# An attention and mixture-of-experts block on one Trainium2 core: which score banks the values and the transposed result borrow

## The chip, the cores and the metric

The kernel runs on one core of a Trainium2 chip. The metric is the device time of one execution in microseconds (us). The kernel before takes 1802.38 us, the median of three runs (1798.22 to 1803.74).

## The reference, cut to what matters

The block has two halves, and both are computed for 32 sequences of 256 tokens with 128 features. The first half is attention with 16 heads of width 64, behind a layer norm, a modulation and an RMS norm. The second half is a mixture of experts on the same tokens. Only the attention half is touched by the change.

```
h = layernorm(x) * (1 + ca) + sa
normed = h * rsqrt(mean(h * h) + eps)
q, k, v = normed @ W_qkv.T + b_qkv          # 16 heads of 64
scores = q @ k.T, masked above the diagonal
attn = softmax(scores, axis=-2)             # over the queries
x = x + ga * ((attn @ v) @ W_o.T + b_o)
...
x = x + gb * experts(layernorm(x) * (1 + cb) + sb)
```

## The kernel before, in words

**The order of the work.** Each engine has its own instruction stream, written out by hand, and the streams meet in counting semaphores. The attention loop runs over 32 sequences `b`. A sequence has eight pairs of heads, and a step `u` (0 to 3) takes two pairs, `g` and `g + 1`. So the attention has 128 steps. The first two and the last two sequences stand outside a hardware loop, and the loop body holds two sequences, an even and an odd one. The expert half follows the attention and has its own functions.

**What TensorE does in a step** (the function `sequence` from line 999). It computes the scores of pair `g`, then of pair `g + 1` (`scores`, line 939, its matmuls on L949). It then multiplies the exponentials of the step before with its scaled values (`attend`, line 954, L964), first pair and second pair. It projects queries and keys of the next step's two pairs (`project`, line 933, through the helper `three`, L325 to L327). Then comes a piece that depends on the step: a quarter of the values (`values`, line 927) in steps 0 and 1, two quarters for the next sequence in step 3, and in step 2 the transposes of the next sequence's normalized input (`transpose_normed`, line 921, L924). In step 1 the previous sequence's attention result is transposed as well (`transpose_att`, line 980, L983). Last comes the output projection of the step before (`project_out`, line 969).

**The banks.** PSUM (the memory that TensorE writes) has eight banks here. `pS[0]` to `pS[3]` take the scores: pair `g` has `pS[0]` and `pS[1]`, pair `g + 1` has `pS[2]` and `pS[3]`. `pZ` takes the attended values, `pO` the output projection, and `pQ[0]` and `pQ[1]` the queries and keys. There is no bank of their own for the values, the transposed result and the transposed input. They borrow a score bank after VectorE has masked the scores out of it, and they must be read out before the next scores are written there.

**What the other engines do in a step.** VectorE (`sequence` from line 1224) first takes the reciprocals for the step before's second pair (`sums`, L1200). These wait for ScalarE's exponentials of that pair. Then it masks the scores of both pairs and takes their minima (`mask_and_min`, L1209, a custom operation with an accumulator read after each, four tiles for a pair). After that come the reciprocals of pair `g`, the low part of the attended values (`z_low`, L1195), parts of the next sequence's norm, and the borrowed banks: `value_rows` (L1191) adds the bias and writes the values to SBUF, `residual` (L1216) adds the transposed result to `x`. In step 3 it begins the norm of the sequence after next.

ScalarE takes the exponentials of pair `g` as soon as the first mask is there (L1096), then `z_high` (L1108), then queries and keys of the next step's pairs (L1086 and L1087, twice), then the exponentials of pair `g + 1`. In step 2 the high part of the transposed input (`normed_hi`, L1082) stands between the two pairs of queries and keys. In step 1 the attention result of the sequence before (`att_out`, L1103) comes first. GpSimd scales the values by the reciprocals (`scale_v`, L816) and does a part of the norm. SyncE loads one row of modulation for each sequence and issues no other transfer in the steady part of the attention.

**The waits around the change.** Semaphore `s_masked` counts masked heads: `g * 2 + 2` means that pair `g` is out of its banks, `g * 2 + 4` that pair `g + 1` is too. `v_done` counts the value quarters that are read out, and `x_added` the residuals. Ahead of each step's first scores TensorE waits for `v_done`, in step 2 for `x_added` too:

```
if u or not is_first(b):
    pe.wait_ge(v_done, b * 4 + (2, 3, 4, 4)[u])
if u == 2 and not is_first(b):
    pe.wait_ge(x_added, b)
scores(pe, g, 2 * u)
```

Behind them on TensorE's queue stands everything of the step. Inside `scores` there are waits for the queries and keys (`qk_done`) and for the masks of the step before.

Of the kernel before, what the change touches and what calls it, by code (L numbers as in the profile page):

```python
# [22 lines left out]
def adaln_block_kernel(nc, x, W_qkv, b_qkv, W_o, b_o, gate_w, gate_bias, w_gate, w_up, w_down,  # L23
# [24 lines left out]
    with ExitStack() as ctx:  # L48
# [150 lines left out]
        s_masked = sem("s_masked")  # L199
# [93 lines left out]
        def is_first(b):  # L293
            return isinstance(b, int) and b == 0
# [632 lines left out]
        def values(pe, b, par, chunk, bank):  # L927
            half, k = chunk // 2, chunk % 2
            toks = slice(k * P, (k + 1) * P)
            cols = slice(half * 512, (half + 1) * 512)  # L930
            three(pe, bank[:], nT_hi[:, par, toks], nT_lo[:, par, toks], wv_hi[:, cols], wv_lo[:, cols]).then_inc(v_ps, 1)
# [7 lines left out]
        def scores(pe, g, j):  # L939

            pe.wait_ge(qk_done, g + 1)
            if not (isinstance(g, int) and g < 2):
                pe.wait_ge(s_masked, g * 2 - 2)
            for k in range(KT):
                keys = slice(k * P, (k + 1) * P)
                cols = slice(0, S) if k == 0 else slice(S, SW)
                for h in range(2):
                    r = slice(h * DH, (h + 1) * DH)
                    ins = pe.matmul(pS[j % 2 * 2 + h][:, cols], qk_sb[r, j % 2, 1, keys], qk_sb[r, j % 2, 0, k * P:S],  # L949
                                    start=True, stop=True)  # L950
                    if k == KT - 1:
                        ins.then_inc(s_ps, 1)
# [27 lines left out]
        def transpose_att(pe, b, bank):  # L980
            pe.wait_ge(att_done, b + 1)
            for k in range(KT):
                ins = pe.transpose(bank[:, k * P:(k + 1) * P], attT[:, k * P:(k + 1) * P], ident[:])  # L983
            ins.then_inc(attT_ps, 1)

        @block.tensor
        def _(pe):
            prologue_pe(pe)
            transpose_normed(pe, 0)
            pe.wait_ge(nT_hi_done, 1)  # L990
            pe.wait_ge(nT_lo_done, 1)
            project(pe, 0, 0, 0)
            project(pe, 1, 0, 1)
            pe.wait_ge(qk_done, 1)
            values(pe, 0, 0, 0, pQ[0])
            pe.wait_ge(qk_done, 2)
            values(pe, 0, 0, 1, pQ[1])

            def sequence(b, par):
                g0 = b * PAIRS  # L1000
                for u in range(QUADS):
                    q = b * QUADS + u
                    g = g0 + 2 * u
                    if u or not is_first(b):
                        pe.wait_ge(v_done, b * 4 + (2, 3, 4, 4)[u])
                    if u == 2 and not is_first(b):
                        pe.wait_ge(x_added, b)
                    scores(pe, g, 2 * u)
                    if u == 3 and not is_last(b):
                        pe.wait_ge(nT_hi_done, b + 2)  # L1010
                        pe.wait_ge(nT_lo_done, b + 2)
                    elif u == 0 and is_first(b):
                        pe.wait_ge(nT_lo_done, 1)
                    scores(pe, g + 1, 2 * u + 1)
                    if u:
                        attend(pe, q - 1, u - 1)
                    elif not is_first(b):
                        attend(pe, q - 1, QUADS - 1)

                    if u == 0:  # L1020
                        if is_first(b):
                            pe.wait_ge(v_done, 2)
                        project(pe, 2, par, 0)
                        project(pe, 3, par, 1)
                        pe.wait_ge(s_masked, g * 2 + 2)
                        values(pe, b, par, 2, pS[0])
                    elif u == 1:
                        project(pe, 4, par, 1)
                        project(pe, 5, par, 0)
                        pe.wait_ge(s_masked, g * 2 + 2)  # L1030
                        if not is_first(b):
                            transpose_att(pe, b - 1, pS[1])
                        values(pe, b, par, 3, pS[0])
                    elif u == 2:
                        project(pe, 6, par, 1)
                        project(pe, 7, par, 0)
                        if is_last(b):
                            pe.wait_ge(qk_done, g0 + 7)
                            input_transposes(pe, 0)
                        else:  # L1040
                            pe.wait_ge(s_masked, g * 2 + 4)
                            transpose_normed(pe, b + 1)
                    elif not is_last(b):
                        project(pe, 0, 1 - par, 0)
                        project(pe, 1, 1 - par, 1)
                        pe.wait_ge(s_masked, g * 2 + 2)
                        values(pe, b + 1, 1 - par, 0, pS[0])
                        values(pe, b + 1, 1 - par, 1, pS[1])
                    else:
                        logits(pe, 0, 0)  # L1050

                    if u:
                        project_out(pe, q - 1, u - 1, b)
                    elif not is_first(b):
                        project_out(pe, q - 1, QUADS - 1, b - 1)

            each_sequence(pe, sequence)
            attend(pe, NB * QUADS - 1, QUADS - 1)
            project_out(pe, NB * QUADS - 1, QUADS - 1, last_b)
            pe.wait_ge(qk_done, NB * PAIRS)  # L1060
            transpose_att(pe, last_b, pQ[0])
            ffn_tensor(pe)
# [89 lines left out]
        def _(dve):  # L1152
# [60 lines left out]
            def residual(b, bank):  # L1213
                dve.wait_ge(attT_ps, b + 1)
                t = x_all[:, bass.ds(b * KT, KT), :]
                dve.tensor_tensor(t, bank[:, 0:S].rearrange("p (k d) -> p k d", k=KT), t, ALU.add).then_inc(x_added, 1)  # L1216
# [12 lines left out]
            def sequence(b, par):  # L1229
                for u in range(QUADS):  # L1230
                    q = b * QUADS + u
                    g = b * PAIRS + 2 * u
                    if u:
                        sums(g - 1, 2 * u - 1)
                    elif not is_first(b):
                        sums(g - 1, PAIRS - 1)
                    mask_and_min(g, 2 * u)
                    mask_and_min(g + 1, 2 * u + 1)
                    sums(g, 2 * u)
                    if u or not is_first(b):  # L1240
                        z_low(q - 1)
                    if u == 2 and not is_last(b):
                        normed_lo(b + 1, 1 - par)
                    if u < 2 and not is_last(b):
                        norm(b + 1, 1 - par, u + 1)
                    if u == 0:
                        value_rows(b, par, 2, pS[0])
                    if u == 1:
                        if not is_first(b):
                            residual(b - 1, pS[1])  # L1250
                        value_rows(b, par, 3, pS[0])
                    if u == 3:
                        if not is_last(b):
                            value_rows(b + 1, 1 - par, 0, pS[0])
                            value_rows(b + 1, 1 - par, 1, pS[1])
                        if is_first(b):
                            dve.wait_ge(x_loaded[0], 16)
                        if isinstance(b, int) and b == 1:
                            dve.wait_ge(x_loaded[1], 16)
                            dve.wait_ge(x_loaded[2], 16)  # L1260
                        if not (isinstance(b, int) and b >= NB - 2):
                            norm(b + 2, par, 0)
                    if is_first(b) and u == 2:
                        gates(dve, then)
                    if is_last(b):
                        if u == 0:
                            dve.wait_ge(raw_lo, RAW_LOTS * PIECES)
                            dve.wait_ge(x_added, SPC)
                            layer_norm(dve, 0, 0)
                            layer_norm(dve, 0, 1)  # L1270
                        if u == 1:
                            layer_norm(dve, 0, 2)
                            layer_norm(dve, 0, 3)
                        if u == 2:
                            input_out(dve, 0)
# [37 lines left out]
```

## Time and profile before

| what | value |
|---|---|
| median of three runs | 1802.38 us |
| the profiled execution's own time | 1801.29 us |
| its span, first to last instruction | 1799.6 us |
| TensorE matmul busy | 1703.9 us (95% of the span) |
| VectorE busy | 1261.0 us (70%) |
| ScalarE busy | 1031.6 us (57%) |
| GpSimd busy | 327.8 us (18%) |
| scores on TensorE (L949), first and last start | 30.4 us and 895.9 us |

The profiled execution is one run, so its own time and not the median is what durations from the trace add up to. The attention fills the stretch up to about 896 us, and the experts fill the rest. The shares of busy time are averages over both halves. A row of the timeline has the start in us from the span's beginning, the duration in us, the engine, the line, the operation, its output and inputs and its shape, and in brackets the idle time of the engine before it with what ended it. "issue" there means that no semaphore update that the profile shows ended the idle time.

### The profile page before, as it was taken

The numbers are of one execution on the slowest core, as the hardware profiler recorded it, in microseconds if no ns is written. First come the engines' busy times: TensorE is split into PE (matmuls) and PEld (weight loads), VectorE is DVE, ScalarE is ACT, GpSimd is POOL, SyncE is SP. The second block draws the span as 40 slices with busy tenths as digits, with TensorE's granted clock in tenths as the row PEclk, the third lists the DMA queues.
The fourth block names the chain that finished last, engine by engine and source line by source line (L and its number), as shares of the span: only waits on it lengthen the run. The fifth ranks groups of instructions, "written<-read, shape, count | busy, mean of one in ns | idle before, by whom it ended". The sixth has DMA issues, their size and how long they took to land.

```text
span 1799.6 us, 36215 instructions
## 1 busy us (share of the span) xinstructions
PE 1703.9 (95%) x10356; PEld 1286.5 (71%) x10356; DVE 1261.0 (70%) x4923; ACT 1031.6 (57%) x3227; POOL 327.8 (18%) x483
## 2 busy tenths in 40 slices
PE   6789999999999999999989999999999999999998
PEld 4677777777777777777756666666666666666665
DVE  4566766776677676677667777777777777767774
ACT  4788888888888888888823333323333233333232
POOL 4432332333332332332200000000000000000000
PEclk9899999999999999999989999999999999999999
DMA  8100000000000000000000000000000000000000
GB/s 208 49 5 6 6 5 3 6 6 3 6 6 3 6 6 3 6 6 1 2 0 6 1 7 7 7 6 1 6 6 7 6 7 0 6 7 6 6 1 12
DMA packets 26058, 19.98 MB, mean 11 GB/s; under 512 B 6752, under 2 KB 23296, under 8 KB 25984
## 3 DMA queue, kind: packets, MB, share of 16 engines
q1 hardware_dynamic: 25984, 19.20, 4.0%
q14 instruction: 53, 0.43, 0.1%
q8 instruction: 21, 0.34, 0.1%
HBM read 14.97 MB, written 4.23 MB: 11 GB/s over the span
## 4 chain that ended last, share of the span: by engine, by line
PE 58%; ACT 20%; issue 13%; DVE 6%; POOL 1%; DMA 0%; DVEq 0%; SPq 0%; ACTq 0%; POOLq 0%
PE bank L514 16%; ACT s_sb L1096 14%; PE bank L325 11%; PE bank L327 11%; PE bank L326 10%; PE bank L508 4%; ACT qk_sb L1087 3%; PE bank L964 2%; DVE s_sb L1209 2%; ACT qk_sb L1086 2%; PE bank L949 1%; ACT zT_hi L1108 1%; POOL vn L816 1%; DVE v_sb L1191 1%; DVE rz L1200 1%
## 5 line engine op out<-in xcount | busy, mean ns | idle before, releaser
L1096 ACT ACTIVATE s_sb<-s_sb,smin 128x256 f32<-128x256 f32 (+1 forms) x1024 | 453.1, 450 | 107.5 <-DVE smin L1209 107.5
L562 ACT ACTIVATE act_sb<-bank 128x512 f32<-128x512 f32 x336 | 200.6, 597 | 547.0 <-PE bank L327 546.8
L325 PE MATMUL bank<-hT_hi,wgu_hi 128*128 128x512 f32 x672 | 379.5, 565 | 4.9 <-DVE x_all L1216 4.9
L594 DVE TENSOR_TENSOR prod_sb<-bank,act_sb 128x512 f32<-128x512 f32 x336 | 231.2, 688 | 170.4 <-PE bank L327 124.1
L514 PE MATMUL bank<-hid,wd 128*128 128x512 f32 x672 | 342.8, 591 | 0.0
L1209 DVE CUSTOM_DVE_ANT_0 s_sb<-bank,causal 128x256 f32<-128x256 f32 (+1 forms) x1024 | 295.1, 353 | 7.5 <-issue 6.5
L327 PE MATMUL bank<-hT_hi,wgu_lo 128*128 128x512 f32 x672 | 267.4, 398 | 0.0
L326 PE MATMUL bank<-hT_lo,wgu_hi 128*128 128x512 f32 x672 | 265.0, 394 | 0.0
L604 DVE TENSOR_TENSOR hid<-bank,prod_sb 128x512 f32<-128x512 f32 x320 | 219.8, 687 | 44.1 <-PE bank L514 34.4
L816 POOL TENSOR_TENSOR vn<-v_sb,rz 128x256 f32<-128x256 f32 x256 | 156.8, 613 | 497.5 <-DVE rz L1200 497.5
L964 PE MATMUL bank<-s_sb,vn 128*64 128x256 f32 (+1 forms) x2048 | 204.5, 336 | 34.0 <-POOL vn L816 30.9
L949 PE MATMUL bank<-qk_sb 64*128 64x256 f32 (+1 forms) x2048 | 202.2, 336 | 33.2 <-DVE v_sb L1191 32.5
L949 PEld LDWEIGHTS bank<-qk_sb 64*128 64x128 f32 x2048 | 168.4, 187 | 66.6 <-issue 48.0
L1096 ACT ACTIVATION_READ_ACCUMULATOR s_sb<-s_sb,smin 128x1 f32 x1024 | 199.6, 195 | 0.0
L964 PEld LDWEIGHTS bank<-s_sb,vn 128*64 128x64 f32 x2048 | 127.6, 137 | 95.2 <-POOL vn L816 24.8
L325 PEld LDWEIGHTS bank<-hT_hi,wgu_hi 128*128 128x128 f32 x672 | 127.0, 189 | 86.0 <-issue 62.1
L326 PEld LDWEIGHTS bank<-hT_lo,wgu_hi 128*128 128x128 f32 x672 | 127.1, 189 | 82.4 <-issue 65.4
L1200 DVE RECIPROCAL rz<-zsum 128x4 f32<-128x4 f32 x256 | 45.6, 178 | 171.4 <-ACT s_sb L1096 171.1
L325 PE MATMUL bank<-nT_hi,wqk_hi 128*128 128x256 f32 x512 | 159.2, 311 | 1.1 <-DVE nT_lo L1183 1.1
L327 PEld LDWEIGHTS bank<-hT_hi,wgu_lo 128*128 128x128 f32 x672 | 126.8, 189 | 30.5
L514 PEld LDWEIGHTS bank<-hid,wd 128*128 128x128 f32 x672 | 126.2, 190 | 29.8 <-issue 1.4
L326 PE MATMUL bank<-nT_lo,wqk_hi 128*128 128x256 f32 x512 | 146.2, 286 | 0.0
(164 smaller groups left out, 2676.0 us busy)
## 6 DMA issues: line engine op xcount, KB each, us to landing
mod_bc<-mod_rows SPq DMA_DIRECT2D x32, 128.0 KB, 2.9
out_dram<-x_all SPq DMA_DIRECT2D x16, 256.0 KB, 2.3
stage<-in_L_attn_W_qkv_dram SPq DMA_DIRECT2D x1, 1536.0 KB, 7.7
stage<-in_L_attn_W_o_dram SPq DMA_DIRECT2D x1, 512.0 KB, 8.8
s_sb<-in_L_wmod_dram SPq DMA_DIRECT2D x1, 384.0 KB, 2.9
x_all<-in_L_attn_x_dram SPq DMA_DIRECT2D x1, 256.0 KB, 3.5
stage<-L_ffn_anchor_w_gate_dram SPq DMA_DIRECT2D x1, 256.0 KB, 7.9
stage<-n_L_ffn_anchor_w_up_dram SPq DMA_DIRECT2D x1, 256.0 KB, 7.8
```

The lines of the kernel that those rows point to most:

```text
L325: pe.matmul(dst, lhs_hi, rhs_hi, start=start, stop=False)
L326: pe.matmul(dst, lhs_hi, rhs_lo, start=False, stop=False)
L327: return pe.matmul(dst, lhs_lo, rhs_hi, start=False, stop=stop)
L514: pe.matmul(pY[:], wd[:, t, :], hid[:, t % 3], start=(t == 0), stop=(t == FT - 1)).then_inc(down_done, 1)
L562: act.activation(act_sb[:, q], pG[q][:], ACT.Silu).then_inc(silu_done, 1)
L594: dve.tensor_tensor(prod_sb[:, q], pU[q][:], act_sb[:, q], ALU.mult).then_inc(au_done, 1)
L604: dve.tensor_tensor(hid[:, t % 3], pC[t % 2][:], prod_sb[:, q], ALU.mult).then_inc(hid_done, 1)
L816: pool.tensor_tensor(vn[:, j % 4].rearrange("p k (h d) -> p k h d", d=DH), v_sb[:, :, j * P:(j + 1) * P].rearrange("p k (h d) -> p k h d", ...
L949: ins = pe.matmul(pS[j % 2 * 2 + h][:, cols], qk_sb[r, j % 2, 1, keys], qk_sb[r, j % 2, 0, k * P:S], start=True, stop=True)
L964: ins = pe.matmul(pZ[h * DH:(h + 1) * DH, p * S + k * P:p * S + S], vn[:, j % 4, k, h * DH:(h + 1) * DH], src[:, 0:S] if k == 0 else src[: ...
L1096: ins = act.activation(s_sb[:, n, cols], s_sb[:, n, cols], ACT.Exp, bias=smin[:, n, k:k + 1], scale=-1.0, accum_out=zsum[:, j % 4, k, h:h ...
L1209: ins = dve.tensor_tensor_reduce(s_sb[:, n, cols], pS[j % 2 * 2 + h][:, cols], causal[:, cols], 1.0, 3e38, ALU.add, ALU.min, smin[:, n, k: ...
```

## The change

The values of every step and the transposed attention result now borrow the banks of the second pair of heads (`pS[2]`, `pS[3]`), not those of the first pair. They wait for the masks of the second pair, and the waits for `v_done` and `x_added` stand between the scores of the first and of the second pair. VectorE reads the same data from the new banks, in the same order. The number of instructions on every engine is the same as before, and no transfer is touched.

```diff
@@ TensorE, each step @@
+                    scores(pe, g, 2 * u)
                     if u or not is_first(b):
                         pe.wait_ge(v_done, b * 4 + (2, 3, 4, 4)[u])
                     if u == 2 and not is_first(b):
                         pe.wait_ge(x_added, b)
-                    scores(pe, g, 2 * u)
...
@@ step 0 @@
-                        pe.wait_ge(s_masked, g * 2 + 2)
-                        values(pe, b, par, 2, pS[0])
+                        pe.wait_ge(s_masked, g * 2 + 4)
+                        values(pe, b, par, 2, pS[3])
@@ step 1 @@
-                        pe.wait_ge(s_masked, g * 2 + 2)
+                        pe.wait_ge(s_masked, g * 2 + 4)
                         if not is_first(b):
-                            transpose_att(pe, b - 1, pS[1])
-                        values(pe, b, par, 3, pS[0])
+                            transpose_att(pe, b - 1, pS[2])
+                        values(pe, b, par, 3, pS[3])
@@ step 3 @@
-                        pe.wait_ge(s_masked, g * 2 + 2)
-                        values(pe, b + 1, 1 - par, 0, pS[0])
-                        values(pe, b + 1, 1 - par, 1, pS[1])
+                        pe.wait_ge(s_masked, g * 2 + 4)
+                        values(pe, b + 1, 1 - par, 0, pS[2])
+                        values(pe, b + 1, 1 - par, 1, pS[3])
...
@@ VectorE @@
-                        value_rows(b, par, 2, pS[0])
+                        value_rows(b, par, 2, pS[3])
...
-                            residual(b - 1, pS[1])
-                        value_rows(b, par, 3, pS[0])
+                            residual(b - 1, pS[2])
+                        value_rows(b, par, 3, pS[3])
...
-                            value_rows(b + 1, 1 - par, 0, pS[0])
-                            value_rows(b + 1, 1 - par, 1, pS[1])
+                            value_rows(b + 1, 1 - par, 0, pS[2])
+                            value_rows(b + 1, 1 - par, 1, pS[3])
```

## Rows read from the trace of the kernel before

**Rows 1.** Busy time, 400 to 600 us: PE, PEld, DVE, ACT, POOL; then granted clock.

```profile
400.00:600.00 200.00, 186.90 (x1619) 154.87 (x1619) 139.82 (x772) 172.72 (x645) 63.24 (x99) 1.00 0.02 5
```

**Rows 2.** Waits from 100 to 850 us: who waited for whom, total us, times, longest.

```profile
ACT s_sb L1096 <- DVE smin L1209: 99.9, 112, 1.4
...
PE bank L949 <- DVE v_sb L1191: 30.9, 84, 0.7
...
PE bank L964 <- POOL vn L816: 18.1, 28, 0.7
...
DVE s_sb L1209 <- issue: 6.5, 39, 0.3
```

**Rows 3.** The chain that ended last, 387 to 414 us, shares by line.

```profile
by line: ACT s_sb L1096 42.2%; issue 39.1%; ACT qk_sb L1087 6.7%; DVE s_sb L1209 5.5%; ACT qk_sb L1086 4.7%; ACT zT_hi L1108 3.0%; DVE rz L1200 1.7%; DVE smin L1209 1.5%; DVEq L312 0.5%; DVE unused L314 0.4%; ACTq L1092 0.3%; POOL vn L816 0
```

**Rows 4.** Timeline, end of a step 1 and the step 2 after it.

```profile
406.36 0.68 DVE L1191 TENSOR_TENSOR v_sb<-bank,bv_rows 128x512 f32<-128x512 f32 x1
...
406.50 0.27 PE L327 MATMUL bank<-zT_hi,woT_lo 128*128 128x256 f32 x1
...
407.26 1.58 PE L949 MATMUL bank<-qk_sb 64*128 64x256 f32 x16 [0.49 <-DVE v_sb L1191]
...
407.69 0.20 ACT L1096 ACTIVATION_READ_ACCUMULATOR s_sb<-s_sb,smin 128x1 f32 x1
407.93 0.18 DVE L1200 RECIPROCAL rz<-zsum 128x4 f32<-128x4 f32 x1 [0.89 <-ACT s_sb L1096]
408.19 0.61 POOL L816 TENSOR_TENSOR vn<-v_sb,rz 128x256 f32<-128x256 f32 x1 [0.66 <-DVE rz L1200]
408.26 0.42 DVE L1209 CUSTOM_DVE_ANT_0 s_sb<-bank,causal 128x256 f32<-128x256 f32 x1 [0.15 <-issue]
...
408.77 1.52 PE L964 MATMUL bank<-s_sb,vn 128*64 128x256 f32 x16
...
408.94 0.51 ACT L1096 ACTIVATE s_sb<-s_sb,smin 128x256 f32<-128x256 f32 x1 [1.04 <-DVE smin L1209]
...
410.70 0.57 ACT L1108 ACTIVATE zT_hi<-bank 128x512 fp32r<-128x512 f32 x1
...
411.24 0.47 ACT L1086 ACTIVATE qk_sb<-bank,nbq 128x256 f32<-128x256 f32 x1
...
411.61 0.47 ACT L1087 ACTIVATE qk_sb<-bank,bqkv 128x256 f32<-128x256 f32 x1
...
411.76 0.38 PE L924 MATMUL bank<-ident,normed 128*128 128x128 f32 x2
...
412.18 0.39 ACT L1082 ACTIVATE nT_hi<-bank 128x256 fp32r<-128x256 f32 x1
```

**Rows 5.** Timeline of the step 3 after it.

```profile
412.75 0.28 PE L327 MATMUL bank<-zT_hi,woT_lo 128*128 128x256 f32 x1
...
412.96 1.58 PE L949 MATMUL bank<-qk_sb 64*128 64x256 f32 x16
...
415.07 0.18 DVE L1200 RECIPROCAL rz<-zsum 128x4 f32<-128x4 f32 x1 [2.04 <-ACT s_sb L1096]
...
415.26 0.42 DVE L1209 CUSTOM_DVE_ANT_0 s_sb<-bank,causal 128x256 f32<-128x256 f32 x1
...
415.93 0.51 ACT L1096 ACTIVATE s_sb<-s_sb,smin 128x256 f32<-128x256 f32 x1 [0.90 <-DVE smin L1209]
415.99 0.87 PE L964 MATMUL bank<-s_sb,vn 128*64 128x256 f32 x8 [0.65 <-POOL vn L816]
...
417.49 0.08 DVE L1209 DVE_READ_ACCUMULATOR2_ANT smin<- 128x1 f32 x1
...
417.71 0.57 ACT L1108 ACTIVATE zT_hi<-bank 128x512 fp32r<-128x512 f32 x1
...
418.19 0.45 ACT L1086 ACTIVATE qk_sb<-bank,nbq 128x256 f32<-128x256 f32 x1
...
418.33 0.39 PE L325 MATMUL bank<-wv_hi,nT_hi 128*128 128x512 f32 x1
```

## The prediction

> **What bounds the kernel now.** I read four views. First, busy time by stretch: in 200 us of steady attention TensorE is busy for 186.90, ScalarE for 172.72, VectorE for 139.82, at a granted clock of 1.00 [rows 1]. Read alone, that makes TensorE the bound, and its 13 us of idle time all there is to win. Second, the waits: ahead of the scores TensorE waited 84 times for a value read-out, 30.9 us in all; that is the wait which the change moves. ScalarE waited 112 times for the first minima of a step, 99.9 us [rows 2]. With 28 sequences in that stretch these are three waits of TensorE and four of ScalarE per sequence. Third, the chain of waits through four steps: nearly all of it lies on ScalarE (its exponentials alone 42.2%) and on hand-overs ("issue" 39.1%), with VectorE's reciprocal and mask between; no line of TensorE is among its larger shares [rows 3].
>
> So a loop through two engines sets the pace, not TensorE. The last exponentials of a step end; VectorE takes their reciprocals, then masks the first pair; ScalarE resumes. The timeline shows it closed: in a step 2 the last read of ScalarE ends at 407.89, the reciprocal runs 407.93 to 408.11, the mask begins at 408.26, the exponentials at 408.94 [rows 4]. In a step 3 the reciprocal ends at 415.25 and the mask begins at 415.26; the exponentials follow the mask by 0.67 us, as by 0.68 in step 2 [rows 4, 5]. There the scores had long been done, since no value read-out stood before them. The reader is to see that both steps have the same reciprocal and the same instruction behind it, and that only the one whose scores were held up has 0.15 us in between.
>
> The Trainium skill says on "Trainium Kernel Development and Optimization", section "Performance Expectations", that matmul busy time is a bad measure of how near a kernel is to its limit, because matmuls are pipelined, and that the busy share of weight loads is a better one. The trace agrees: 154.87 us of weight loads stand beside ScalarE's 172.72 [rows 1]. By the matmul row the sum would be the whole wait of TensorE, by this rule only what reaches ScalarE.
>
> **The change, part by part.**
>
> *The wait moved on TensorE.* At the step shown the output projection's last matmul starts at 406.50, and the scores start at 407.26 [rows 4]. Where nothing holds them the scores follow 0.21 us after that start (412.75 to 412.96) [rows 5]. So they can come at 406.71, 0.55 us sooner. What of this reaches ScalarE is in three places.
>
> (a) *The mask of the first pair.* Its delay behind the reciprocal, which comes from scores that are not there yet, is 6.5 us in 39 cases [rows 2]: one per sequence in step 2, and some of step 0 in the odd sequences. Without the delay 0.01 us is left each time, as in step 3 [rows 5]; the gain is 6.5 - 39 x 0.01 = 6.1 us. Bounds: 0, if the "issue" is VectorE's own, and 6.5. I take 6.1, since step 3 has the same instructions and no gap.
>
> (b) *The transposed input in step 2.* ScalarE's second activation of queries and keys starts at 411.61, and the next one, on the transposed input, at 412.18: 0.57 us, where two that follow at once are 0.37 apart (411.24 to 411.61) [rows 4]. The transposes run 411.76 to 412.14 on TensorE, so ScalarE waits for them; 0.20 us are lost. With TensorE 0.55 us sooner they come before ScalarE is ready, even if ScalarE itself is 0.15 us sooner by (a). Gain 28 x 0.20 = 5.6 us; bounds 0 and 5.6.
>
> (c) *The first queries of step 2.* After `z_high` they start 0.54 us later (410.70 to 411.24) [rows 4], in step 3 0.48 us (417.71 to 418.19) [rows 5]. The projection is just late there, by 0.06 us. Gain 28 x 0.06 = 1.7 us; bounds 0 and 1.7.
>
> *What TensorE waits for instead.* The second half of `attend` needs the scaled values, and those hang on the same reciprocal: GpSimd ends at 408.80, and step 3 shows TensorE held there for 0.65 us, 28 times [rows 2, 5]. In step 2 that half starts near 409.53 (408.77 plus half of 1.52), 0.73 us after GpSimd's end [rows 4]. With 0.55 us less it nearly meets it. So most of TensorE's idle time moves to that place and is not saved. That is why 30.9 us shrink to 13.4.
>
> *The added hold for the second pair's masks.* Values and transposed result must now see both pairs masked. In step 3 the last minimum ends at 417.57 and the values begin at 418.33 [rows 5]: 0.76 us to spare. TensorE cannot eat this up by being early, because `attend` ties it to the reciprocal that the masks follow as well. Behind that wait stand the values and the output projection, then the next scores; for them VectorE's read-out and ScalarE's next step wait. Cost 0, bounds 0 and the second rival's price.
>
> *The hold now between the two pairs.* The values are read out by 407.04 and TensorE took 0.22 us to go on [rows 4]. The scores of the first pair take about 0.79 us (half of 1.58) from 406.71, so the second pair's turn comes at 407.50, when the count is there. Behind the hold stand the second scores, `attend` and the projections; VectorE's second mask would wait, but it begins 1.1 us behind the first. Step 3 already has other waits in that place, and its 16 matmuls take the same 1.58 us [rows 5]. Cost 0; from below nothing too.
>
> *The banks and the read-outs.* VectorE reads `pS[3]` while TensorE writes `pS[0]` and `pS[1]`, which did not happen before. The nearest row: the mask of step 2 reads one pair's banks while the other pair's scores are written, and takes 0.42 us, as in step 3 where no scores are written [rows 4, 5]. Cost 0. Instructions and transfers are unchanged in number, SyncE's and GpSimd's queues are not passed by anything.
>
> **Sum.** 6.1 + 5.6 + 1.7 = 13.4 us off the profiled execution's 1801.29 us (span 1799.6 and 1.7 around it): 1787.9. The median of the runs shown is 1.1 us above that execution, so I forecast 1789.0 us. I count nothing for the first two and last two sequences.
>
> **The rivals.**
>
> *Only the masks gain.* If ScalarE's later starts in step 2 have another cause, (a) alone is left: 1802.4 - 6.1 = 1796.3. For it: the profile names no releaser at 412.18. Against: the transposes end 0.04 us before it.
>
> *Nothing reaches ScalarE; the change does not do what it says.* TensorE's wait goes wholly to `attend`, and the 0.15 us belong to VectorE's own issue. Time 1802.4. For it: the profile books them under "issue". Against: step 3.
>
> *TensorE is the bound after all.* Then the moved wait is saved whole, 30.9 us [rows 2]: 1771.5. For it: 93% busy. Against: the chain, and the held `attend`.
>
> *Slower: the wait for the second pair's masks.* It decides once these masks come more than 0.76 us later against TensorE's arrival. Each 0.1 us beyond that, at three places in 28 sequences, holds up the values and all behind them by up to 8.4 us in all. At 0.3 us beyond, the gain of 13.4 meets 25.2: 1814. For it: the mask pair takes 2.31 us (415.26 to 417.57) [rows 5], and TensorE comes up to 0.55 us sooner. Against: the tie through `attend`.
>
> **How the numbers follow.** About 0.3% (5.4 us) is what a measurement of this kernel can tell from no change. Forecast 0.62, its own range 1785 to 1793; masks only 0.14; nothing 0.12; TensorE bound 0.06; slower 0.06. The first two and the fourth are faster by over 0.3%: 0.82. The range 1784 to 1799 holds the forecast, the masks alone and the edge of "nothing", near 0.8.
>
> **What would show it.** After: the wait of L949 on L1191 gone or under 5 us; that of L964 on L816 in three or four places per sequence, not one; the 39 gaps before L1209 gone; in step 2 the transposed input 0.37 us behind the queries and keys; ScalarE's wait for the minima near 94 us; the expert half the same. Wrong: a wait of TensorE on L1209 ahead of the values, a second score half that starts late, or a mask that still stands 0.15 us behind its reciprocal with the scores done.

## The result, and the profile after

| | before | after |
|---|---|---|
| median | 1803.06 us (4 runs, 1798.22 to 1803.85) | 1786.32 us (4 runs, 1785.95 to 1787.26) |
| profiled execution | 1801.29 us, span 1799.6 | 1787.26 us, span 1785.5 |
| ratio | | 0.9913, 95% interval 0.9895 to 0.9932 |

The change makes the kernel faster by 0.87%, 15.7 us by the ratio. The forecast was 1789.0 us.

The waits of the changed kernel from 100 to 850 us (who waited for whom, total us, times, longest) answer to [rows 2]:

```profile
ACT s_sb L1096 <- DVE smin L1209: 95.5, 114, 2.1
...
PEld bank L964 <- POOL vn L816: 27.7, 69, 0.6
...
PEld bank L325 <- DVE zT_lo L1195: 19.4, 41, 0.6
...
PE bank L964 <- POOL vn L816: 9.9, 28, 0.4
PE bank L325 <- DVE zT_lo L1195: 9.8, 28, 0.4
DVE nT_lo L1183 <- ACT nT_hi L1082: 8.3, 28, 0.3
```

Two rows of before are missing: the scores on L949 wait for no read-out any more (30.9 us before), and the masks on L1209 no longer start late in 39 places (6.5 us before). The busy times from 110 to 840 us (TensorE's matmuls are the second number), before and after:

```profile
110.00:840.00 730.00, 682.15 (x5895) 565.31 (x5893) 511.90 (x2810) 630.24 (x2346) 228.45 (x356) 1.00 0.02 5
```

```profile
110.00:840.00 730.00, 709.00 (x6022) 575.72 (x6019) 522.98 (x2878) 636.94 (x2397) 231.73 (x362) 1.00 0.02 5
```

TensorE's idle time fell from 47.9 to 21.0 us in 730, by more than the kernel gained. The rest of what it was freed from is partly new waits and partly matmuls that are held longer and count as busy, such as the scores of step 2 below. Its weight loads now stand 69 times for the scaled values (L816), some 2.5 times per sequence, 27.7 us where 28 places had 24.8 us before. And a wait is there that the forecast did not name: the output projection of step 2 waits 28 times for the low part of the attended values (L1195), 9.8 us. ScalarE's wait for the minima came down to 95.5 us.

The timeline of one step 2 in the changed kernel, beside that of [rows 4]:

```profile
821.83 0.28 PE L327 MATMUL bank<-zT_hi,woT_lo 128*128 128x256 f32 x1
821.94 0.68 DVE L1191 TENSOR_TENSOR v_sb<-bank,bv_rows 128x512 f32<-128x512 f32 x1
...
822.04 1.73 PE L949 MATMUL bank<-qk_sb 64*128 64x256 f32 x16
...
823.27 0.20 ACT L1096 ACTIVATION_READ_ACCUMULATOR s_sb<-s_sb,smin 128x1 f32 x1
...
823.51 0.18 DVE L1200 RECIPROCAL rz<-zsum 128x4 f32<-128x4 f32 x1 [0.89 <-ACT s_sb L1096]
...
823.70 1.60 PE L964 MATMUL bank<-s_sb,vn 128*64 128x256 f32 x16
823.70 0.42 DVE L1209 CUSTOM_DVE_ANT_0 s_sb<-bank,causal 128x256 f32<-128x256 f32 x1
823.77 0.61 POOL L816 TENSOR_TENSOR vn<-v_sb,rz 128x256 f32<-128x256 f32 x1 [0.66 <-DVE rz L1200]
...
824.38 0.51 ACT L1096 ACTIVATE s_sb<-s_sb,smin 128x256 f32<-128x256 f32 x1 [0.90 <-DVE smin L1209]
...
826.15 0.57 ACT L1108 ACTIVATE zT_hi<-bank 128x512 fp32r<-128x512 f32 x1
...
826.63 0.45 ACT L1086 ACTIVATE qk_sb<-bank,nbq 128x256 f32<-128x256 f32 x1
...
826.77 0.38 PE L924 MATMUL bank<-ident,normed 128*128 128x128 f32 x2
...
826.98 0.46 ACT L1087 ACTIVATE qk_sb<-bank,bqkv 128x256 f32<-128x256 f32 x1
...
827.34 0.37 ACT L1082 ACTIVATE nT_hi<-bank 128x256 fp32r<-128x256 f32 x1
```

The scores start at 822.04, 0.21 us after the last projection matmul starts, while VectorE still reads the values out (821.94 to 822.62). The mask begins at 823.70, 0.01 us after the reciprocal ends, where it was 0.15. ScalarE waits 0.90 us instead of 1.04. The queries come 0.48 us after `z_high` instead of 0.54, and the transposed input 0.36 us behind the queries and keys instead of 0.57. The 16 score matmuls take 1.73 us instead of 1.58: the hold between the two pairs costs 0.15 us here. Nobody is late by it: the mask starts right behind the reciprocal, and the second half of the attended values starts on average 0.92 to 0.93 us behind the reciprocal's start in step 2, as in step 1 (0.92), where nothing holds the scores.

For the stages I use one measure: the time from the first exponentials of a step to those of the next, averaged over steps 12 to 111 of each trace by their place in the loop pass (8 steps, an even and an odd sequence). The sum of the eight is the pass.

| step | even 0 | 1 | 2 | 3 | odd 0 | 1 | 2 | 3 | pass |
|---|---|---|---|---|---|---|---|---|---|
| before, us | 6.44 | 6.60 | 6.99 | 6.58 | 6.51 | 6.58 | 6.99 | 6.82 | 53.52 |
| after, us | 6.44 | 6.44 | 6.70 | 6.43 | 6.44 | 6.44 | 6.70 | 6.82 | 52.41 |

A pass gains 1.11 us, and 14 passes 15.5 us, as much as the whole result. The time from one step to the next contains the next step's mask, so the 0.15 us at the mask of step 2 stand in the column of step 1, and those of the odd step 0 in the column of the even step 3.

### The profile page after: what moved, and what is told of

Its sections match the earlier page's. It is cut to its first block, busy times and chain, and to the rows that moved or that the text cites. A ratio compares the mean times of both kernels' runs of the same rounds, so it can differ in the third digit from the quotient of the medians.

```text
span 1785.5 us, 36215 instructions
## 1 busy us (share of the span) xinstructions
PE 1719.1 (96%) x10356; PEld 1288.1 (72%) x10356; DVE 1260.5 (71%) x4923; ACT 1024.6 (57%) x3227; POOL 327.6 (18%) x483
## 4 chain that ended last, share of the span: by engine, by line
PE 64%; issue 14%; ACT 14%; DVE 5%; POOL 2%; DMA 0%; DVEq 0%; SPq 0%; POOLq 0%; ACTq 0%
PE bank L514 16%; PE bank L325 13%; PE bank L327 12%; PE bank L326 12%; ACT s_sb L1096 10%; PE bank L508 4%; PE bank L964 3%; PE bank L949 3%; DVE s_sb L1209 2%; ACT qk_sb L1087 2%; ACT qk_sb L1086 2%; POOL vn L816 1%; DVE rz L1200 1%; DMA stage<-in_L_attn_W_o_dram 0%; POOL wgu_lo L845 0%
## 5 line engine op out<-in xcount | busy, mean ns | idle before, releaser
L1209 DVE CUSTOM_DVE_ANT_0 s_sb<-bank,causal 128x256 f32<-128x256 f32 (+1 forms) x1024 | 295.3, 353 | 0.3 <-PE bank L949 0.2
L816 POOL TENSOR_TENSOR vn<-v_sb,rz 128x256 f32<-128x256 f32 x256 | 156.7, 613 | 482.8 <-DVE rz L1200 482.8
L964 PE MATMUL bank<-s_sb,vn 128*64 128x256 f32 (+1 forms) x2048 | 216.5, 340 | 28.6 <-POOL vn L816 25.2
L949 PE MATMUL bank<-qk_sb 64*128 64x256 f32 (+1 forms) x2048 | 206.8, 339 | 0.0
L964 PEld LDWEIGHTS bank<-s_sb,vn 128*64 128x64 f32 x2048 | 126.8, 137 | 102.4 <-POOL vn L816 27.7
L949 PEld LDWEIGHTS bank<-qk_sb 64*128 64x128 f32 x2048 | 169.0, 186 | 30.6 <-ACT qk_sb L1087 0.4
```

Of the source, the lines that this page charges most:

```text
L816: pool.tensor_tensor(vn[:, j % 4].rearrange("p k (h d) -> p k h d", d=DH), v_sb[:, :, j * P:(j + 1) * P].rearrange("p k (h d) -> p k h d", ...
L964: ins = pe.matmul(pZ[h * DH:(h + 1) * DH, p * S + k * P:p * S + S], vn[:, j % 4, k, h * DH:(h + 1) * DH], src[:, 0:S] if k == 0 else src[: ...
L1209: ins = dve.tensor_tensor_reduce(s_sb[:, n, cols], pS[j % 2 * 2 + h][:, cols], causal[:, cols], 1.0, 3e38, ALU.add, ALU.min, smin[:, n, k: ...
```

## The experiments

Every kernel was timed in five rounds beside the kernel before on the same chip. The pass is the measure above.

| kernel | median us | ratio to before, 95% interval | pass us |
|---|---|---|---|
| step 1 alone | 1791.39 | 0.9925 (0.9911 to 0.9939) | 52.61 |
| steps 0 and 3 alone | 1800.01 | 0.9982 (0.9971 to 0.9993) | 53.29 |
| banks moved, wait put back | 1803.21 | 0.9998 (0.9987 to 1.0009) | 53.52 |
| before, transposed input later | 1795.35 | 0.9952 (0.9935 to 0.9968) | 53.07 |
| after, transposed input later | 1787.35 | 0.9917 (0.9900 to 0.9933) | 52.44 |
| after, norm earlier | 1784.51 | 0.9897 (0.9881 to 0.9912) | 52.02 |
| after, mask ahead of reciprocals | 1853.96 | 1.0272 (1.0256 to 1.0288) | 56.72 |
| before, mask ahead of reciprocals | 1874.24 | 1.0392 (1.0378 to 1.0407) | 58.31 |
| norm earlier and mask ahead | 1849.23 | 1.0254 (1.0240 to 1.0268) | 56.28 |
| norm earlier, one head ahead | 1797.16 | 0.9968 (0.9957 to 0.9979) | 52.93 |
| the same in step 3 alone | 1781.23 | 0.9885 (0.9866 to 0.9904) | 51.83 |

**The change in two halves.** The first kernel moves only step 1's borrowed banks, the second only those of steps 0 and 3.

```diff
-                    if u or not is_first(b):
+                    if u != 2 and (u or not is_first(b)):
                         pe.wait_ge(v_done, b * 4 + (2, 3, 4, 4)[u])
...
                     scores(pe, g, 2 * u)
+                    if u == 2 and (u or not is_first(b)):
+                        pe.wait_ge(v_done, b * 4 + (2, 3, 4, 4)[u])
+                    if u == 2 and u == 2 and not is_first(b):
+                        pe.wait_ge(x_added, b)
...
```

(The second kernel has the condition the other way: steps 0 and 1 wait behind the first scores. The values whose step waits ahead stay in `pS[0]` and `pS[1]`.)

> Only step 1's values and transposed result borrow the second pair's banks, so only step 2's first scores are set free; steps 0 and 3 stay as in the kernel before. Theory (the loop through ScalarE's exponentials and VectorE's mask sets the pace): in each of 28 sequences the mask of step 2 gains 0.15 us, the transposed input 0.20 and the queries 0.06, some 11.5 us together, so 1791 to 1792 us. Rival (TensorE is the bound, and each wait taken off it is saved): the waits of step 2 are 0.59 us in the mean, 28 x 0.59 = 16.5 us, so 1786.5 us, as with the whole change.

> The other part alone: the values of steps 0 and 3 borrow the second pair's banks, so the first scores of steps 1 and 0 are set free; step 1's stay as before. Theory: only step 0 of the odd sequences has a mask that its scores hold up, 14 x (0.15 + 0.06) = 3 us, so about 1800 us. Rival (TensorE the bound): the waits of steps 0 and 1 are 0.25 and 0.26 us, 28 x 0.51 = 14.3 us, so about 1789 us.

The waits of both, the first kernel's row first. In these two kernels the value read-out stands four lines further down, on L1195:

```profile
PE bank L949 <- DVE v_sb L1195: 14.5, 56, 0.3
```

```profile
PE bank L949 <- DVE v_sb L1195: 20.7, 28, 0.8
```

Of the 30.9 us of this wait the first kernel keeps 14.5 us in 56 places, the second 20.7 us in 28. So the first takes 16.4 us off it and the second 10.2, since in the second TensorE comes sooner to step 2 and waits longer there. In time the first gains 12.1 us (1803.49 to 1791.39) and the second 3.5. The rival had 16.5 and 14.3; the theory had 11.5 and 3. By the pass the halves are 0.91 and 0.23 us, together 1.14 against 1.11 for the whole. Step by step the first kernel is shorter only in steps 1 and 2 (0.16 and 0.14 us, and twice 0.29), the second only in the even step 3 and the odd step 0 (0.15 and 0.07 us), and these are the falls of the whole change in the same columns. So the gain does not follow TensorE's wait, it follows the places where ScalarE's loop was held up.

**The banks without the moved wait.**

```diff
+                    if u or not is_first(b):
+                        pe.wait_ge(v_done, b * 4 + (2, 3, 4, 4)[u])
+                    if u == 2 and not is_first(b):
+                        pe.wait_ge(x_added, b)
                     scores(pe, g, 2 * u)
-                    if u or not is_first(b):
-                        pe.wait_ge(v_done, b * 4 + (2, 3, 4, 4)[u])
-                    if u == 2 and not is_first(b):
-                        pe.wait_ge(x_added, b)
```

> The changed kernel with its banks and its longer hold for the second pair's masks, but with the waits for the read-outs put back ahead of the first pair's scores. Theory: the gain comes from the moved wait alone, and the longer hold costs nothing, since 0.76 us are to spare: the time of the kernel before, 1803 us within 2. Rivals: if the choice of banks itself helped, faster than 1799 us; if the longer hold cost something that the moved wait hides, slower than 1807 us.

```profile
PE bank L949 <- DVE v_sb L1191: 30.6, 83, 0.7
...
DVE s_sb L1209 <- issue: 6.1, 36, 0.2
```

The time and the pass are those of the kernel before, and both rows are back. Other banks and the longer hold for the masks cost and gain nothing; the moved wait is all. The second row also settles whose the late masks were: they come and go with the scores, though the profile books them under "issue".

**One term by itself.** The second term of the sum can be had without touching TensorE:

```diff
                         queries_keys_out(g + 2, (2 * u + 2) % PAIRS, banks_of[0])
-                        if u == 2 and not is_last(b):
-                            normed_hi(b + 1, 1 - par)
                         queries_keys_out(g + 3, (2 * u + 3) % PAIRS, banks_of[1])
+                        if u == 2 and not is_last(b):
+                            normed_hi(b + 1, 1 - par)
```

> The kernel before, with ScalarE's activation on the transposed input put behind the second pair of queries and keys in step 2, so that it has no transposes to wait for; TensorE's order, waits and banks are as before. Theory: the 0.20 us that ScalarE loses there are gained without any change on TensorE, 28 x 0.20 = 5.6 us, so about 1797.5 us. Rival (TensorE the bound, or the 0.20 us are something else than a wait for the transposes): 1803 us as before.

> The changed kernel with ScalarE's activation on the transposed input put behind the second queries and keys, the edit that gained some 8 us in the kernel before. Theory: the changed kernel's TensorE is early enough that ScalarE waits for no transposes any more, so the same edit has nothing left to gain: 1786 us within 3. Rival (the activation's place in ScalarE's order is worth something in itself): about 1778 us.

The timeline of a step 2 in the first of these, the kernel before with this edit:

```profile
411.06 0.47 ACT L1087 ACTIVATE qk_sb<-bank,bqkv 128x256 f32<-128x256 f32 x1
...
411.20 0.38 PE L924 MATMUL bank<-ident,normed 128*128 128x128 f32 x2
...
411.41 0.47 ACT L1086 ACTIVATE qk_sb<-bank,nbq 128x256 f32<-128x256 f32 x1
...
411.77 0.48 ACT L1087 ACTIVATE qk_sb<-bank,bqkv 128x256 f32<-128x256 f32 x1
...
412.13 0.39 ACT L1082 ACTIVATE nT_hi<-bank 128x256 fp32r<-128x256 f32 x1
```

ScalarE's four activations now start 0.35 to 0.36 us apart, the last after transposes that have long ended (411.58), and the pass is 0.45 us shorter, 6.3 us in 14 passes (the medians say 8.1 us). In the changed kernel the same edit leaves the pass at 52.44 us. So that term is a wait for TensorE, it is worth about 0.22 us per sequence, and the change had taken it already.

**What holds the changed kernel: VectorE's norm.** The reciprocal at the start of an even sequence still came 0.41 us behind the exponentials.

```diff
+                    if u == 2:
+                        ...
+                        if not (isinstance(b, int) and b >= NB - 2):
+                            norm(b + 2, par, 0)
                     if u < 2 and not is_last(b):
                         norm(b + 1, 1 - par, u + 1)
...
                     if u == 3:
...
-                        if not (isinstance(b, int) and b >= NB - 2):
-                            norm(b + 2, par, 0)
```

> The changed kernel, with VectorE's first part of the norm of the sequence after next moved from the end of step 3 to step 2, where VectorE is idle for some 2 us. In the changed kernel's trace the reciprocal at the start of an even sequence still comes 0.40 us late behind the exponentials, once per loop pass. Theory (the loop of exponentials, reciprocal and mask sets the pace, so a late VectorE there is time lost): 14 x 0.40 = 5.6 us less than the changed kernel, about 1780.7 us. Rival 1: the delay is that of the loop's own branch, not of the norm ahead of it: 1786 us. Rival 2 (TensorE the bound): VectorE's norm matters to nobody, 1786 us.

Its row for ScalarE's wait, from 100 to 850 us:

```profile
ACT s_sb L1096 <- DVE smin L1209: 90.3, 115, 1.1
```

The reciprocal now comes 0.03 us behind the exponentials in every step, and the pass is 52.02 us, 0.39 shorter: 5.4 us in 14 passes, as the loop theory had it. The medians say only 1.8 us (runs 1780.96 to 1786.05), and the intervals of the two ratios overlap; the rest may be hidden by the start of the kernel, which differs from execution to execution (last section), but no run here separates the two.

**A shorter loop, and why it is longer.** If the mask need not wait for the reciprocal, ScalarE's 0.90 us should shrink.

```diff
+                    mask_and_min(g, 2 * u)
                     if u:
                         sums(g - 1, 2 * u - 1)
                     elif not is_first(b):
                         sums(g - 1, PAIRS - 1)
-                    mask_and_min(g, 2 * u)
```

> The changed kernel, with VectorE's reciprocals of the step before put behind the mask of the first pair, not ahead of it. The scores of the first pair now stand ready about 0.7 us before the last exponentials end, so the mask no longer has to wait for ScalarE. Theory: ScalarE's wait of 0.90 us per step shrinks, and the scaled values come about 0.4 us later, so the tie through the second half of the attended values becomes the limit: between 1750 and 1775 us. Rival (TensorE the bound already after the change): no gain, 1786 us, or slower, because the attended values wait longer.

> The same reordering of VectorE in the kernel before. There the scores come just before or just after the reciprocal, so the mask has little to gain from standing first. Theory: the gain is smaller than in the changed kernel, 1785 to 1800 us, because the first scores still stand behind the read-out of the values; only with the moved wait does the reordering pay in full. Rival: the reordering is worth the same in both kernels, so the two changes are independent.

> The changed kernel with both: the norm in step 2 and the mask ahead of the reciprocals. Theory: the two add up where both lie on the loop; once the mask does not wait for the late reciprocal, the norm may matter less: between the time of the reordering alone and 5.6 us less.

The three kernels are slower than the kernel before by 46 to 71 us, and by 65 to 71 us than the same kernel without the reordering. The first two expectations missed. The third asked only for the norm's share on top of the reordering, and that came out (4.7 us less than the reordering alone). Two rivals came nearer: "slower, because the attended values wait longer" in the first run, and an edit that is worth about the same in both kernels in the second, though as a loss (68 and 71 us). Two waits of the changed kernel with this order, and the timeline of one of its steps 2:

```profile
PE bank L964 <- POOL vn L816: 82.0, 106, 1.2
DVE s_sb L1209 <- issue: 68.0, 79, 0.9
```

```profile
399.37 1.58 PE L949 MATMUL bank<-qk_sb 64*128 64x256 f32 x16
...
400.25 0.20 ACT L1096 ACTIVATION_READ_ACCUMULATOR s_sb<-s_sb,smin 128x1 f32 x1
400.37 0.42 DVE L1209 CUSTOM_DVE_ANT_0 s_sb<-bank,causal 128x256 f32<-128x256 f32 x1 [0.91 <-issue]
...
401.05 0.51 ACT L1096 ACTIVATE s_sb<-s_sb,smin 128x256 f32<-128x256 f32 x1 [0.60 <-DVE smin L1209]
...
401.48 0.17 DVE L1200 RECIPROCAL rz<-zsum 128x4 f32<-128x4 f32 x1
...
401.74 0.61 POOL L816 TENSOR_TENSOR vn<-v_sb,rz 128x256 f32<-128x256 f32 x1 [2.07 <-DVE rz L1200]
...
402.40 0.87 PE L964 MATMUL bank<-s_sb,vn 128*64 128x256 f32 x8 [0.66 <-POOL vn L816]
```

The exponentials are read out by 400.45, but the reciprocal waits until 401.48 behind a mask that itself stood 0.91 us idle for the scores. The scaled values and the second half of the attended values move back with it, and with them all that TensorE does up to the next scores. TensorE now waits for the scaled values in every step (82.0 us in 106 places, against 9.9 us in 28 in the changed kernel). A second loop has closed: scores, mask, reciprocal, scaled values, attended values, projections, scores. In step 1, averaged as above, its parts are 1.00 us from scores to mask, 1.11 to the reciprocal, 0.92 to the second half of the attended values and 4.05 to the next scores. They add up to 7.08 us, the whole step. My expectation took the scores' lead of the changed kernel as given; the lead was there because the reciprocal came first.

The next two kernels put the reciprocals between the masks of the first pair's two heads, in all steps and in step 3 alone:

```diff
-            def mask_and_min(g, j):
+            def mask_and_min(g, j, between=None):
...
                     ins.then_inc(s_masked, 1)
+                    if between and h == 0:
+                        between()
```

> The kernel with the norm in step 2, and in every step the reciprocals of the step before put between the masks of the first pair's two heads, not ahead of both as in the changed kernel and not behind both as in the slower run. Theory after that run: a second loop goes through TensorE (scores, mask, reciprocal, scaled values, second half of the attended values, projections, next scores), and each us of mask ahead of the reciprocal lengthens it. By the rows of the changed kernel this loop takes 0.58 (one head's mask) + 0.96 (reciprocal to attended values) + 4.6, 4.85, 4.6 and 5.3 us on TensorE in the four steps, 25.5 us per sequence, against 26.0 us of the loop that it would replace: 28 x 0.5 = 14 us less than with the norm alone, 1765 to 1775. Rival (whatever stands ahead of the reciprocals costs its own length, 0.58 us in 112 steps): slower, above 1830 us.

> The same in step 3 alone, where the first pair's scores stand ready 0.85 us before the last exponentials end, so that one head's mask of 0.58 us delays no reciprocal. Theory: ScalarE starts step 3 some 0.85 us sooner, and half of that is lost again in step 0, whose scores TensorE cannot give sooner: 0.4 us per sequence, 28 x 0.4 = 11 us less than with the norm alone, 1768 to 1776 us. Rival (TensorE the bound): no gain, 1781 to 1786 us.

With one head ahead in all steps the time is 1797.16 us, neither the expected 1765 to 1775 nor the rival's 1830. The direction of the second-loop theory holds: with half the mask ahead the pass falls from 56.28 to 52.93 us. Its sum missed: the four steps take 6.38, 6.53, 6.30 and 7.26 us in the trace, 26.5 per sequence against 25.5 expected. About half of the difference is TensorE's stretch from the second half of the attended values to the next mask, 19.9 us per sequence where 19.35 were added up. The other half is step 3, whose reciprocal starts 1.12 us behind the first mask and not 0.58, because there it waits 0.48 us for ScalarE's exponentials. In step 3 alone it is the fastest kernel here, 1781.23 us. It beats the kernel before clearly and the changed one by its pass (51.83 against 52.41 us) and its median, while the intervals of their ratios just overlap. But its pass is 51.83 us, 0.19 less than with the norm alone, 2.7 us in 14 passes and not 11. The timeline of such a step 3 shows where the rest stayed:

```profile
404.92 0.42 DVE L1209 CUSTOM_DVE_ANT_0 s_sb<-bank,causal 128x256 f32<-128x256 f32 x1 [0.35 <-issue]
...
405.59 0.51 ACT L1096 ACTIVATE s_sb<-s_sb,smin 128x256 f32<-128x256 f32 x1
...
405.72 0.18 DVE L1200 RECIPROCAL rz<-zsum 128x4 f32<-128x4 f32 x1 [0.17 <-ACT s_sb L1096]
...
407.57 0.60 ACT L1108 ACTIVATE zT_hi<-bank 128x512 fp32r<-128x512 f32 x1
...
408.47 0.47 ACT L1086 ACTIVATE qk_sb<-bank,nbq 128x256 f32<-128x256 f32 x1 [0.30 <-PE bank L327]
```

ScalarE starts the step without waiting, at 405.59, and then stands for TensorE twice: `z_high` starts 1.98 us later instead of 1.77 (824.38 to 826.15 above), and the queries 0.90 us after that instead of 0.48. That is TensorE's chain behind the scaled values. Against the kernel with the norm alone ScalarE starts step 3 1.01 us sooner (step 2 falls from 6.71 to 5.70 us), and step 3 takes 0.84 us longer (6.42 to 7.26), so most of the lead is lost again in the same step.

## Why the prediction was right

The bound, the terms and the forecast held; the step that says where TensorE's freed time goes did not.

**The bound.** Right. ScalarE's loop through VectorE's reciprocal and mask set the pace of the steps. The two halves of the change tell it from a TensorE bound: they took 16.4 and 10.2 us off TensorE's wait and 12.7 and 3.2 us off 14 passes (12.1 and 3.5 us by the medians).

**The sum.** 13.4 us were forecast and the steady passes gave 15.5. Term (a), the masks, was 6.1 us; the columns with the masks fell by 0.16, 0.14 and 0.15 us, 6.3 us in 14 passes. Terms (b) and (c) were 7.3 us for step 2; that step fell by 0.29 us (6.99 to 6.70), 8.2 us in 28 sequences. Not counted was the odd step 0, which fell by 0.07 us, 1.0 us in 14 passes: there too the queries came late behind `z_high`, by 0.53 us before and 0.48 after, as in term (c). So the terms were sized slightly small, one place of term (c) was left out, and none was missing in kind.

**The costs put at nothing.** The longer hold for the second pair's masks cost nothing, alone too. (The upper bound that the prediction gives it, "the second rival's price", is that of its fourth rival.) The hold between the pairs is not quite empty: 0.15 us inside the scores of step 2, hidden behind the reciprocal. A second score half that starts late was one of the prediction's signs of being wrong; it showed, too small to matter. The read-out ended 0.58 us after the scores' start (822.04 to 822.62), where the prediction's numbers had 0.33 (406.71 to 407.04). Reading one bank while others are written showed no cost; the read-out took 0.68 us before and after.

**Where TensorE waits instead.** This step missed. The prediction moved most of TensorE's freed time to the scaled values and gave that as the reason why 30.9 us shrink to 13.4. The scaled values do hold TensorE more often (2.5 places per sequence in the row of weight loads and one in that of matmuls, where three or four were forecast), but hardly longer in sum. Averaged as above, the second half of `attend` starts 0.70 us behind the first where nothing holds it. What it starts later than that adds up to 1.64 us per pass before and 1.69 after: step 3 gave back what steps 0 and 1 took, and its wait of 0.65 us is 9.9 / 28 = 0.35 now. The freed time went elsewhere. From the second half of `attend` to the next scores the steps other than step 2 lost 2.44 us per pass. In step 2 that stretch grew by 0.96 us per pass, where the output projection waits for the low part of the attended values (9.8 us in 28 places), which the prediction did not name. Another 0.31 went into the hold between the pairs of step 2. The scaled values took only 0.05, and 1.11 are left, the gain. The forecast did not rest on this step, since its terms were read from ScalarE's and VectorE's rows.

**What matmul busy time said.** The Trainium skill warns on "Trainium Kernel Development and Optimization", section "Performance Expectations", against judging by matmul busy time. The traces agree: 93% of busy time there would have put all 30.9 us on the path, and half of them arrived. In the changed kernel the same row is at 97% (709.00 of 730 us), and moving VectorE's norm still took 5.4 us off 14 passes.

**The first two sequences.** I counted nothing, and the profiled execution lost 2.8 us there: step 8's exponentials begin that much later than before (101.38 to 104.22). By the clock rows below I take this for the spread of the start, not for the change; that is argued, not tried.

## What to carry to other kernels

When no engine is full, look for the loop of hand-overs that closes on itself, and count a removed wait only where it held up that loop: half of TensorE's 30.9 us came through, and an edit on ScalarE alone got 0.45 us of a pass. Here a buffer was better borrowed from the consumer that comes last in the step, since the producer of the first was then free to run ahead. Before an operation is moved out of one loop, follow what else hangs on the operation that it passes: the reciprocal fed a second loop through TensorE, and 65 to 71 us went there.

## What the runs showed of the hardware

The start of this kernel is not the same in each execution. Busy times from 20 to 110 us, with TensorE's granted clock in the third column from the right, of the kernel before, the changed kernel, the kernel with step 1 alone, and the one with the wait put back:

```profile
20.00:110.00 90.00, 68.85 (x523) 56.32 (x522) 50.75 (x253) 64.97 (x224) 42.77 (x54) 0.92 0.37 87
```

```profile
20.00:110.00 90.00, 69.88 (x503) 57.07 (x503) 47.87 (x235) 62.89 (x215) 41.86 (x53) 0.89 0.35 84
```

```profile
20.00:110.00 90.00, 68.75 (x476) 57.20 (x475) 47.77 (x232) 60.14 (x204) 40.73 (x51) 0.85 0.37 86
```

```profile
20.00:110.00 90.00, 70.46 (x542) 57.52 (x541) 52.95 (x260) 67.51 (x229) 43.38 (x56) 0.94 0.38 87
```

The clock has two levels, 1.2 and 2.4 GHz, and in this stretch TensorE waits up to 2.98 us for scaled values (the longest in the changed kernel, at 39.89 us) and falls to the lower one for a part of it; from 110 to 840 us it stays at the full one. The scores of step 8 start at 99.71, 102.28, 105.06 and 97.75 us in these four executions, in the order of the clock. The spread belongs to no edit alone. Runs of the kernel before take 1800.66 to 1801.33 us where the mean granted clock of the execution is 0.991, and 1805.76 to 1807.37 us where it is 0.987; the profiled executions of the kernel before and of the changed kernel are at 0.991 and 0.989. So some 7 us of spread lie in the first 100 us, more than the difference between several of the kernels here, and the steady passes tell them apart where medians do not.
